# Moving dense layer work between the stages of a masked attention layer, with the keys sent ahead of the values

### What does this kernel compute?

```python
def layer(h, p):                        # h: 4 x 1024 x 128, 16 heads of 8
    q, k, v = h @ wq + bq, h @ wk + bk, h @ wv + bv      # split into heads
    scores = einsum('bhqd,bhkd->bhqk', q, k) * scale
    scores = scores * smask             # smask[i, j] = (i & j) == 0
    a = softmax(scores)                 # masked scores are 0 and still count
    att = einsum('bhqk,bhkd->bhqd', a, v) @ wo + bo
    h = _ln(h + att, g1, be1)
    h = _ln(h + gelu(h @ w1 + b1) @ w2 + b2, g2, be2)
    return h
```

### What was edited?

The two tail steps that divide by the denominators move from the end of an iteration into the next one's first score units. The first norm moves from units 1 to 6 to units 4 to 9. The FFN's first half goes to the transposes, its second half and the second norm among the value products. Keys and values have whole buffers instead of halves, so each takes 16 DMAs of twice the size; queries, keys, values and the subset sums have tiles of their own. The next sequence's key projection moves from value unit 8 to 12, its evacuation from unit 12 to the last, and values are projected last. The residual is loaded by DMA instead of copied. A second set of transposes of the maxima goes (VectorE writes the shift into another PSUM buffer instead), and two VectorE steps on the maxima become one.

```diff
-        SPREAD_AFTER = 0
-        PE_SLOT = {1: ["project0"], 3: ["mean0"], 5: ["var0"], 9: ["up00"], 11: ["up01"], 12: ["down0"], 13: ["up10"],
-                   14: ["up11"]}
-        DVE_SLOT = {1: ["add_att"], 3: ["centre0"], 5: ["norm0"], 12: ["add_ffn0"]}
-        ACT_SLOT = {3: ["square0"], 5: ["log0", "rstd0"], 6: ["affine0"], 9: ["gelu00"], 11: ["gelu01"],
-                    13: ["gelu10"], 14: ["gelu11"]}
+        DEN_AFTER, SPREAD_AFTER = 0, 2
+        REC_AFTER, NORM_ATT_AFTER = 0, 2
+        PE_SLOT = {4: ["project0"], 6: ["mean0"], 8: ["var0"]}
+        DVE_SLOT = {4: ["add_att"], 6: ["centre0"], 8: ["norm0"]}
+        ACT_SLOT = {6: ["square0"], 8: ["log0", "rstd0"], 9: ["affine0"]}
         MASK_AFTER = 13
-        RSTD_AFTER, NORM_AFTER, AFFINE_AFTER, RES_AFTER = 5, 7, 7, 8
-        K_AFTER, QV_AFTER, KEV_AFTER = 8, 14, 12
+        PE_EXP_SLOT = {1: ["up10"], 3: ["up11"], 5: ["down1"], 7: ["mean2"], 9: ["var2"]}
+        ACT_EXP_SLOT = {3: ["gelu10"], 6: ["gelu11"], 11: ["square2"], 13: ["log2", "rstd2"], 16: ["affine2"]}
+        DVE_EXP_SLOT = {1: ["add_ffn0"], 8: ["add_ffn1"], 11: ["centre2"], 15: ["norm2"]}
+        ETOK_AFTER, KEV_AFTER = 2, 17
+        K_AFTER, Q_AFTER, V_AFTER = 12, 14, 16
+        UP_BANKS = (acc, red)
+        DOWN_BANKS = (ring[:, 1, 0:HALF], ring[:, 1, HALF:UNIT])
...
@@ DMAs (SyncE)
+            def load_attention(it):
+                sp.wait_ge(s_kev, it + 1)
+                sp.wait_ge(s_full, ONE + it * SUNITS)
+                for h in range(HEADS):
+                    p = slice(h * HD, (h + 1) * HD)
+                    sp.dma_start(kd[p, h % 4 * LO:(h % 4 + 1) * LO, :],
+                                 keys[p].rearrange("p (l j) -> p l j", l=LO)).then_inc(s_kx, 16)
+                sp.wait_ge(s_vev, ONE + it + 1)
+                sp.dma_start(v_dram, vt).then_inc(s_vst, 16)
+                sp.wait_ge(s_pv, ONE + it)
+                sp.wait_ge(s_vst, it * 16 + 16)
+                for h in range(HEADS):
+                    sp.dma_start(vd[h * LO:(h + 1) * LO, h % 4 * HD:(h % 4 + 1) * HD, :],
+                                 v_dram[h * HD:(h + 1) * HD, :].rearrange("d (l j) -> l d j", l=LO))\
+                        .then_inc(s_vx, 16)
...
@@ TensorE
-                pe.wait_ge(s_kx0, it * 256 + 256)
+                pe.wait_ge(s_kx, it * 256 + 256)
...
-                                    last = mm(view_block(dst[p, c:c + n], rs), diag[p, KEYS_AT[jh], p, jr],
-                                              view_queries(k_t[p, :], rs),
-                                              start=True, stop=True)
+                                    last = mm(view_block(dst[p, c:c + n], rs), kd[p, :, j],
+                                              view_queries(qry[p, :], rs), start=True, stop=True)
...
+                        if u == DEN_AFTER:
+                            den_by_token(it - 1)
                         if u == SPREAD_AFTER:
                             spread(it - 1)
...
                 if with_tail:
-                    tail(it - 1, "down1")
-                pe.wait_ge(s_free, ONE + it * SUNITS + SUNITS)
+                    tail(it - 1, "up00")
...
                 if with_tail:
-                    tail(it - 1, "mean2")
-                pe.wait_ge(s_m, it * 4 + 4)
+                    tail(it - 1, "up01")
+                pe.wait_ge(s_m, it * M_STEPS + M_STEPS)
                 for cols in TILE_COLS:
                     last = nc.tensor.transpose(red[:, cols], q_t[:, cols], ident[:])
                 last.then_inc(s_mb, 1)
-                for cols in TILE_COLS:
-                    last = nc.tensor.transpose(ring[:, 0, cols], q_t[:, cols], ident[:])
-                last.then_inc(s_mbe, 1)
                 if with_tail:
-                    tail(it - 1, "var2")
+                    tail(it - 1, "down0")
...
+                    if with_tail:
+                        for step in PE_EXP_SLOT.get(u, ()):
+                            tail(it - 1, step)
                     if with_next and u == K_AFTER:
                         if with_tail:
-                            pe.wait_ge(s_lin, it * ITER_LN)
-                        project(it + 1, "k", ring[:, 0, :])
-                    if with_next and u == QV_AFTER:
+                            pe.wait_ge(s_lnorm, it * ITER_LN + PRE_LN)
+                        project(it + 1, "k", ring[:, 1, :])
+                    if with_next and u == Q_AFTER:
                         pe.wait_ge(s_kev, it + 2)
...
+                    if with_next and u == V_AFTER:
+                        pe.wait_ge(s_qev, it + 2)
                         project(it + 1, "v", ring[:, 1, :])
-                pe.wait_ge(s_den, it * len(LOWP) + len(LOWP))
-                pe.wait_ge(s_dend, it * (len(HIGHP) + 1) + len(HIGHP) + 1)
-                for c, cols in enumerate(TILE_COLS):
-                    last = mm(red[:, c * HEADS:(c + 1) * HEADS], q_t[:, cols], sel[:], start=True, stop=True)
-                last.then_inc(s_dtok, 1)
...
@@ VectorE
-                V.tensor_scalar(m_tok[:, 0:HEADS], m_tok[:, 0:HEADS], floor[:], None, ALU.max).then_inc(s_m, 1)
-                V.tensor_scalar(m_tok[:, HEADS:], m_tok[:, HEADS:], 0.0, None, ALU.max).then_inc(s_m, 1)
...
-                V.tensor_copy(lanes, m_tok[:].unsqueeze(2).broadcast_to([128, BLOCKS, LO])).then_inc(s_m, 1)
...
+                V.tensor_tensor(lanes, spread_lanes(m_tok), spread_lanes(floor), ALU.max).then_inc(s_m, 1)
```

More of the change, by code:

```diff
@@ L192, in adaln_kernel @@
         red = ctx.enter_context(nc.psum_tensor("red", [128, SEQ], F32))
-        diag = sb("diag", [128, 3, 128, BLOCKS // 2])
+        big = sb("big", [128, 24 * SEQ])
+        kd = big[:, 0:4 * SEQ].rearrange("p (m j) -> p m j", j=BLOCKS)
+        vd = big[:, 4 * SEQ:8 * SEQ].rearrange("p (m j) -> p m j", j=BLOCKS)
+        keys, vt, ct, qry = (big[:, (8 + i) * SEQ:(9 + i) * SEQ] for i in range(4))
         score = sb("score", [128, SCORE_COLS])
@@ L212, in adaln_kernel @@
         sel = sb("sel", [128, HEADS])
-        floor = sb("floor", [128, 1])
+        floor = sb("floor", [128, BLOCKS])
         m_tok = sb("m_tok", [128, BLOCKS])
@@ L295, in adaln_kernel @@
         s_vst = sem("v_stored")
[L296 to L299, removed]
+        s_kx = sem("diag_keys_loaded")
+        s_vx = sem("diag_values_loaded")
         s_max = sem("max_steps")
@@ L438, in _ @@
             sp.wait_ge(s_hst, ONE + 16 * BATCH)
[L439 to L476, removed]
@@ new lines, in load_input, with load_tail @@
+            def load_input(i, ahead=0):
+                it = i + ahead
+                sp.wait_ge(s_hst, ONE + it * 16 + 16)
+                sp.sem_inc(s_past, 1)
+                sp.dma_start(wa_s[:], wa[ahead:][bass.ds(i, 1)].rearrange("a p n -> p (a n)")).then_inc(s_wa, 16)
+                sp.dma_start(h_in[:], h_dram[ahead:][bass.ds(i, 1)].rearrange("a p n -> p (a n)")).then_inc(s_h, 16)
+            def load_tail(it):
+                sp.wait_ge(s_lnorm, it * ITER_LN + PRE_LN)
+                sp.sem_inc(s_past, 1)
+                sp.dma_start(res[:], h_dram[bass.ds(it, 1)].rearrange("a p n -> p (a n)")).then_inc(s_res, 16)
+                sp.wait_ge(s_lout, ONE + it * ITER_LN + PRE_LN)
+                sp.sem_inc(s_past, 1)
+                sp.dma_start(wb_s[:], wb[bass.ds(it, 1)].rearrange("a p n -> p (a n)")).then_inc(s_wb, 16)
@@ L478, in _ @@
+            load_input(0)
+            sp.wait_ge(s_zero, 2)
+            load_attention(0)
+            with sp.Fori(0, ITERS - 1) as it:
+                sp.wait_ge(s_qev, it + 1)
+                load_input(it, ahead=1)
+                load_tail(it)
+                sp.wait_ge(s_vx, it * 256 + 256)
+                sp.sem_inc(s_past, 1)
+                load_attention(it + 1)
+            load_tail(ITERS - 1)
             sp.wait_ge(s_fin, ONE + 2 * ITERS - 1)
@@ L562, in tail @@
                     for c in range(FCH):
-                        last = mm(acc[:, t * HALF:(t + 1) * HALF], w2[:, c, :], gl[:, c, :],
+                        last = mm(DOWN_BANKS[t], w2[:, c, :], gl[:, c, :],
                                   start=(c == 0), stop=(c == FCH - 1))
@@ L578, in spread, with den_by_token @@
             def spread(i):
-                pe.wait_ge(s_rec, i * 3 + 3)
+                pe.wait_ge(s_rec, i * REC_STEPS + REC_STEPS)
                 for cols in TILE_COLS:
-                    last = nc.tensor.transpose(red[:, cols], q_t[:, cols], ident[:])
+                    last = nc.tensor.transpose(acc[:, cols], q_t[:, cols], ident[:])
                 last.then_inc(s_denb, 1)
+            def den_by_token(i):
+                pe.wait_ge(s_den, i * len(LOWP) + len(LOWP))
+                pe.wait_ge(s_dend, i * (len(HIGHP) + 1) + len(HIGHP) + 1)
+                pe.wait_ge(s_fin, ONE + i * 2 + 1)
+                for c, cols in enumerate(TILE_COLS):
+                    last = mm(acc[:, c * HEADS:(c + 1) * HEADS], q_t[:, cols], sel[:], start=True, stop=True)
```

(138 more changed lines are left out.)

89 lines of the change are left out of this document (34 added, 55 removed).

### Where does the old version spend its time?

The page is one execution under the profiler, slowest core; times in us unless marked ns, Lnnn a source line. Parts: engine busy times, 40 slices in busy tenths (PEclk is TensorE's granted clock), DMA queues, the critical chain, the costliest instruction groups (busy, mean ns, idle before and its releaser), DMA issues.

```text
span 3503.8 us, 155327 instructions
## 1 busy us (share of the span) xinstructions
PE 2985.4 (85%) x67516; PEld 1985.8 (57%) x67516; DVE 2610.4 (75%) x9159; ACT 1681.6 (48%) x1969; POOL 1335.3 (38%) x2047
## 2 busy tenths in 40 slices
PE   4799898889889888889989988888988988865799
PEld 1656656656655665665666666566566666533333
DVE  3878878787887887787777788788788787745444
ACT  3445454464464554545545446455454554635222
POOL 3425434533632542542443453354254244320000
PEclk8899999999999999999999999999999999986899
DMA  2101101110100110110110110011011011020000
GB/s 80 27 19 39 30 18 39 37 32 18 41 29 20 39 30 18 39 30 18 39 32 20 35 40 30 21 40 30 18 39 30 18 39 37 24 74 4 6 9 9
DMA packets 91026, 104.99 MB, mean 30 GB/s; under 512 B 64881, under 2 KB 68209, under 8 KB 90401
## 3 DMA queue, kind: packets, MB, share of 16 engines
q1 hardware_dynamic: 86944, 82.95, 7.9%
q10 hardware_dynamic: 3456, 12.58, 1.3%
HBM read 53.53 MB, written 29.36 MB: 24 GB/s over the span
## 4 chain that ended last, share of the span: by engine, by line
PE 68%; DVE 14%; ACT 9%; issue 7%; DMA 1%; SPq 0%; DVEq 0%; ACTq 0%
PE acc L648 26%; PE ring L606 14%; DVE red L1026 5%; PE acc L557 5%; PE ring L574 4%; ACT score L847 3%; DVE q_t L1026 3%; PE acc L563 3%; PE acc L738 2%; PE ring L727 2%; PE ring L728 2%; PE acc L540 1%; PE red L668 1%; PE ring L503 1%; PE ring L622 1%
## 5 line engine op out<-in xcount | busy, mean ns | idle before, releaser
L648 PE MATMUL acc<-score,diag 32*32 32x128 f32 (+6 forms) x37440 | 921.1, 251 | 212.0 <-issue 210.0
L648 PEld LDWEIGHTS acc<-score,diag 32*32 32x32 f32 x37440 | 810.2, 136 | 374.5 <-issue 341.9
L1026 DVE TENSOR_TENSOR red<-red,score 128x32 f32<-128x32 f32 (+5 forms) x2520 | 759.8, 302 | 275.8 <-ACT score L847 205.8
L606 PE MATMUL ring<-k_t,diag 32*32 32x64 f32 (+5 forms) x26688 | 866.4, 282 | 67.7 <-ACT score L847 58.4
L1264 POOL TENSOR_TENSOR q_t<-q_t,score 128x64 f32<-128x64 f32 (+4 forms) x1728 | 860.4, 498 | 135.5 <-POOL q_t L1264 0.2
L606 PEld LDWEIGHTS ring<-k_t,diag 32*32 32x32 f32 x26688 | 623.8, 135 | 387.4 <-issue 326.2
L1075 DVE TENSOR_TENSOR score<-red,score 128x64 f32<-128x64 f32 (+6 forms) x3312 | 654.9, 271 | 0.8
L847 ACT ACTIVATE score<-ring 128x1024 f32<-128x1024 f32 (+3 forms) x456 | 419.5, 937 | 485.0 <-PE ring L606 484.9
L865 ACT ACTIVATE score<-score 128x1024 f32<-128x1024 f32 (+3 forms) x456 | 422.0, 966 | 90.9 <-DVE score L1075 79.3
L1239 POOL TENSOR_TENSOR n_t<-n_t 128x512 f32<-128x512 f32 x240 | 293.9, 1225 | 406.5 <-DMA v_scratch<-n_t 389.6
L1093 DVE TENSOR_TENSOR red<-red,score 128x64 f32<-128x64 f32 (+5 forms) x1536 | 387.4, 252 | 63.4 <-DVE red L1093 0.5
(11 more groups left out here) (186 smaller groups left out, 2647.4 us busy)
## 6 DMA issues: line engine op xcount, KB each, us to landing
wb_s<-in_wb SPq DMA_DIRECT2D x24, 581.0 KB, 4.7
h_in<-h_scratch SPq DMA_DIRECT2D x24, 512.0 KB, 5.4
diag<-gl SPq DMA_DIRECT2D x768, 16.0 KB
v_scratch<-n_t SPq DMA_DIRECT2D x24, 512.0 KB, 2.7
diag<-v_scratch SPq DMA_DIRECT2D x768, 16.0 KB
h_scratch<-att ACTq DMA_DIRECT2D x24, 512.0 KB, 3.7
wa_s<-in_wa SPq DMA_DIRECT2D x24, 193.5 KB, 4.9
score<-in_x_t SPq DMA_DIRECT2D x8, 512.0 KB, 6.4
```

What stands on the lines that cost most here:

```text
L606: last = mm(view_block(dst[p, c:c + n], rs), diag[p, KEYS_AT[jh], p, jr], view_queries(k_t[p, :], rs), start=True, stop=True)
L648: last = mm(view_queries(acc[p, :], rs), diag[p, VALS_AT[jh], p, jr], view_block(score[p, col + off:col + off + n], rs), start=(j == 0), s ...
L1026: V.tensor_tensor(r, r, s, ALU.max).then_inc(s_max, 1)
```

### What were the times without the change?

| | before |
|---|---|
| median of 3 runs | 3501.39 us |
| the profiled execution's own time | 3506.08 us |
| its span in the profile | 3503.8 us |
| TensorE matmuls busy | 2985.4 us (85%) |
| VectorE busy | 2610.4 us (75%) |
| ScalarE busy | 1681.6 us (48%) |
| GpSimd busy | 1335.3 us (38%) |
| chain that ended last, by engine | PE 68%, DVE 14%, ACT 9%, issue 7%, DMA 1% |
| DMA packets, and those under 512 B | 91026, 64881 |

### What did the forecast say?

TensorE was taken to bound the kernel before, VectorE the changed score stage. Per iteration -7.5 - 1 + 4.5 + 1 = -3, and 1 more for the clock: -4 us over 23 iterations, about -95 us, so 3405 us, range 3310 to 3500.

### What happened to the run time?

Run time went down by 0.85%.

The changed kernel takes 3468.9 us (median of 4 runs, 3464.46 to 3474.78) against 3498.26 us for the kernel before (4 runs): a ratio of 0.9915, 95% interval 0.9897 to 0.9933, or 29 us less. The forecast was 3405 us.

The account below looks back on a forecast made before the run.

Parts of the forecast that it names:

- The score stage loses 13 us of TensorE's work and, held by VectorE, falls by 7.5 us: Score stage: TensorE's work falls from some 59 to 46 us, VectorE becomes the bound, 7 or 8 us come back.
- The estimate of 55 us: Score stage: its end after some 55 us, with VectorE's 47.2 us of work plus two more microseconds as the bound.
- Around the maxima 1 us is saved: Maxima: two small VectorE steps and 1.0 us of transposes go, half the FFN fills waits; 1 us saved.
- The value stage takes on 9 us and fills 5 of the 7.6 us that TensorE waits for its instructions: Value products: about 9 us net added, 5 of 7.6 us idle at issue filled; the stage grows by 4 to 5.
- Keys up to 3 us late, for 1 us: End of value products: keys evacuated after the last exponential land 0 to 3 us late; 1 us in the sum.
- A higher clock gives 1 us more: Each iteration: a clock above the value stage's 0.91 saves 1 us more.
- The strongest way to slower: engines in order, held up by the second norm: ScalarE and VectorE queues: second norm delays exponentials and keys; 5 us more per iteration, 3525 us; slower 0.12.
- Start and end hardly change: Before and after the iterations: hardly any change in time claimed.
- the forecast 4 us an iteration: Whole iteration: -3 us from the stages and keys, 1 more for the clock, so -4 us over 23 iterations.

### Why was the prediction wrong?

The main cause of the measured outcome is a wait of VectorE. In the changed kernel it stands 8.4 us in each iteration (184.4 us over 22) before its sum with the second down projection, which the change puts after shift unit 8 of the value stage; TensorE has that product only some 20 us into the stage. VectorE takes its work in order, so shifts, denominators and the next maxima come later by that: its last step of an iteration ends 3.4 us after the next score stage has begun, where it ended 0.5 us ahead of it before the change. With this sum and the other VectorE and ScalarE steps of the second norm placed later, and nothing else changed, the kernel took 3380.9 us instead of 3468.9, and the last step ended at 0.6 us. That run also took away a wait of 2.1 us an iteration at the second norm (the kernel before had 2.6 us of it), and which share is whose was not tested. VectorE's share of the chain that ended last would not have told this: it rose from 14% to 30% with the change, and was 34% with the wait gone.

A part of the loss goes through the clock. TensorE stands idle around the start of a score stage, for the keys and for VectorE, and the granted clock of the next 10 us fell from 0.99 to 0.70 on the mean, between the levels of 2.4 GHz (1.00) and 1.2 GHz (0.50). In the changed kernel the score stages that began at 0.50 to 0.55 took 59.3 us, those that began at 0.83 or more 56.0. With VectorE's wait gone the clock there was 0.96, so that run took away the lateness and the low clock together; how much each cost was not separated.

The direction was right; the size was not: 29 us instead of 95. Point by point:

- *The score stage loses 13 us of TensorE's work and, held by VectorE, falls by 7.5 us.* This is the step that failed. It fell by 5.3 us, from 63.1 to 57.9. The estimate of 55 us counted VectorE's work of the stage from its beginning, as if VectorE were free when TensorE starts; it was still at the denominators for 3.4 us. TensorE's busy time fell from 57.2 to 49.4 us on the mean, so by 8 and not by 13, at a clock of 0.92. With VectorE's wait gone it was 46.7 us, and the stage took 54.5 us.
- *Around the maxima 1 us is saved.* 0.8 us, from 9.3 to 8.5: right.
- *The value stage takes on 9 us and fills 5 of the 7.6 us that TensorE waits for its instructions.* TensorE's idle time put down to issue before the products fell from 190.1 to 33.2 us over 22 iterations, 7.1 us in each. With the late keys the stage grew by 4.8 us; 4.5 and 1 for the keys had been forecast. The sum is right, by luck: the keys' part was 2.7 us and the rest only 2.1. In the profiles many of the pieces between these gaps are 127 or 128 matmuls long. By the Trainium skill, Advanced Engine Details and Errata, section ISA Cache, instructions come in cache lines of 256; with one weight load for each matmul the trace agrees. That it is the fetching of instructions was not tested by itself.
- *Keys up to 3 us late, for 1 us.* 2.7 us on the mean, and up to 4.7: more than the 1 us in the sum, and not what limited the kernel. With the keys alone made earlier the idle time went, and the kernel took 3500.7 us, because the denominator product behind the first score unit then waited for VectorE, 4.8 us on the mean.
- *A higher clock gives 1 us more.* This step failed as well. It took the 0.91 of one value stage as the state before; the mean of 22 was 0.96 there, and went to 0.99. In the score stage the clock fell from 0.98 to 0.92, after the idle time, and over the 22 iterations from 0.96 to 0.95. With three matmuls put into that idle time the kernel took 3458.5 us, 10 us less, which is not clear of the noise.
- *The strongest way to slower: engines in order, held up by the second norm.* It was named, and a slower kernel given a chance of 0.12; the mechanism is what happened in part. The main wait was at the down projection ahead of the norm (8.4 us an iteration, and 2.1 at the norm), and its cost came through the denominators more than through the keys: with the wait gone the exponentials ended 17 us earlier in the stage, but the keys were issued only 0.9 us earlier, since their projection comes late on TensorE. By the Trainium skill, PSUM — Partial Sum Buffer, section Engine vs sequencer instructions, the queues of ScalarE and VectorE are strictly first in, first out; the trace agrees, with no shift done for 8.3 us though the scores lay ready.
- *Start and end hardly change.* The sum of the two is small (2.6 us), but its parts are not: the start came 11.5 us earlier and the stretch from the last score stage to the end got 8.8 us longer. The 10.8 us of one VectorE instruction at the start that waited for GpSimd's memsets were missed. With VectorE's wait gone the same stretch took 10.4 us less.

So of the forecast 4 us an iteration 1.2 came. 2.2 went missing in the score stage, 0.2 around the maxima and the 1 us of the clock; the value stage gave 0.7 more than was forecast.

### What carries over to other kernels?

When work moves between stages, move it on every engine's own list: a product put later on TensorE is met too early by an engine whose list runs ahead. Before placing a step, compare when its input is ready with when the engine gets there; here a step that came too early stopped all behind it, and placed later it cost nothing that showed. A wait that ends last isn't the limit until taking it away makes the kernel faster: here the idle time at the keys could be removed whole, and the kernel took 3500.7 us instead of 3468.9. And an idle time can cost more than its own length, where the clock is low after it: the score stages that began at 0.50 to 0.55 took 3.3 us longer than those that began at 0.83 or more.

### What did the runs show of the hardware?

- A 128x4 TENSOR_SCALAR on VectorE took 10.83 us while GpSimd's memsets ran, and 0.17 us when they were over. By the Trainium skill, SBUF — State Buffer, section Who interferes with whom, VectorE in a two-port mode, which such an instruction can enter, contends with GpSimd for a pair of ports, and the one that is first holds it for its whole instruction. The trace agrees in one run: held 3.73 us, till the memset under way ended, though the next memset then ran for 3.54 us. In the kernel before it was held over the start of a further memset, for 10.83 us; why the two differ was not found.
- The granted clock after an idle time of nearly the same length differed. After 3.96 us the first 16 score matmuls took 3.30 us, but the 16 of the denominator product behind them 1.93, and the clock over the first 10 us was 0.86. After 4.15 us it was 0.50 over the next 10 us, which is the level of 1.2 GHz, and the same two groups took 3.64 and 3.59 us. Even after 1.95 us it was not whole: 0.83 over the first 10 us, and 3.31 us for the first 16.
- 16 key loads took 10.7 to 12.7 us to issue whether each moved 16 or 32 KB (10.8 us in the middle of the order for both); 16 value loads took 5.5 to 7.1 us.
